# Output product as three f32r products of high and low parts, and feature halves summed on VectorE ahead of the mean and variance products

### Which function is being tuned?

```python
def _layer(x, wqkv, qs, ksc, wo, lg, lb, w1, b1, w2, b2):
    h = shift_token(x)
    q, k, v = jnp.split(h @ wqkv, 3, axis=-1)
    ...                                   # l2norm, rotary, local_attention
    x = x + o @ wo                        # o: 512 tokens x 512, wo: 512 x 256
    h = shift_token(x)
    mu = h.mean(-1, keepdims=True)
    var = h.var(-1, keepdims=True)
    h = (h - mu) / jnp.sqrt(var + 1e-05) * lg + lb
    h = h @ w1 + b1
    a, g = jnp.split(h, 2, axis=-1)
    h = a * jax.nn.gelu(g, approximate=False)
    return x + h @ w2 + b2

s = attn(layernorm(x)); g = silu(two_layers(layernorm(x)))
out = x + s * g
```

### Which lines change?

`wo` is loaded raw and split into a high part (ScalarE copy to f32r) and a low part (VectorE subtraction), once for each layer; the raw copy and the low part share their place. The attention output of each pair of heads, which one ScalarE copy took out of PSUM, now gets its high part by that copy and its low part by a VectorE subtraction that reads PSUM. Each of the 8 f32 output products of a step becomes three f32r products. VectorE adds the two feature halves of h, and later of the squares, so that mean and variance each take one f32 product in place of two. The sum of h is made before the copy of h into dF. The subtraction of the mean moves ahead of the reduction of squares of tile 0, and the ScalarE square ahead of tile 1's evacuations. Two buffers change place (the squares lie in fhi's place, 1/deviation in FW[:, 2]), which frees the room for the low parts.

```diff
...
@@ -74,7 +79,10 @@
         self.wq_lo = sb("wq_lo", [P, KD, 3 * INNER], F32R)
         self.w1_hi = sb("w1_hi", [P, KD, W1T * P], F32R)
         self.w1_lo = sb("w1_lo", [P, KD, W1T * P], F32R)
-        self.wo = sb("wo", [P, INNER // P, D])
+        self.wo_hi = sb("wo_hi", [P, INNER // P, D], F32R)
+        place = up32(nc.sbuf_base)
+        self.wo_lo = sb("wo_lo", [P, INNER // P, D], F32R)
+        self.wo_raw = nc.alloc_sbuf_tensor_at("w_wo_raw", [P, INNER // P, D], F32, offset=place)
         self.w2 = sb("w2", [P, HT, D])
         self.gcol = sb("g", [P, LAYERS, KD])
         self.bcol = sb("b", [P, LAYERS, KD])
...
@@ -102,7 +110,7 @@
             sp.dma_start(stage[:, :, c:c + HREM], w1[:, :, s * HID + HFULL * P:(s + 1) * HID]).then_inc(self.S["w1_in"], 16)
 
     def load_wo(self, sp, layer):
-        sp.dma_start(self.wo[:, :, :], self.io["wo"][layer].rearrange("(k p) n -> p k n", p=P)).then_inc(self.S["wo_in"], 16)
+        sp.dma_start(self.wo_raw[:, :, :], self.io["wo"][layer].rearrange("(k p) n -> p k n", p=P)).then_inc(self.S["wo_in"], 16)
 
     def load_w2(self, sp, layer):
         sp.dma_start(self.w2[:, 0:HFULL, :], self.io["w2"][layer, 0:HFULL * P].rearrange("(k p) n -> p k n", p=P)).then_inc(self.S["w2_in"], 16)
...
@@ -151,6 +159,15 @@
         dve.wait_ge(self.S["w1_hi"], KD * layer + k + 1)
         dve.scalar_tensor_tensor(out=self.w1_lo[:, k, :], in0=stage[:, k, :], scalar=self.gcol[:, layer, k:k + 1],
                                  in1=self.w1_hi[:, k, :].bitcast(F32), op0=ALU.mult, op1=ALU.subtract).then_inc(self.S["w1_lo"], 1)
+
+
+    def high_wo(self, act, layer):
+        act.wait_ge(self.S["wo_in"], 16 * (layer + 1))
+        act.activation(self.wo_hi[:, :, :], self.wo_raw[:, :, :], ACT.Copy).then_inc(self.S["wo_hi"], 1)
+
+    def low_wo(self, dve, layer):
+        dve.wait_ge(self.S["wo_hi"], layer + 1)
+        dve.tensor_tensor(self.wo_lo[:, :, :], self.wo_raw[:, :, :], self.wo_hi[:, :, :].bitcast(F32), ALU.subtract).then_inc(self.S["wo_lo"], 1)
 
 
     def b1_products(self, pe, layer, stage, ps):
...
@@ -383,6 +400,7 @@
                 if not front:
                     for k in range(KD):
                         W.high_w1(act, 0, stage1, k)
+                    W.high_wo(act, 0)
                 if front:
                     qk_evac(i, 0)
                     qk_evac(i, 1)
...
@@ -500,6 +518,7 @@
                         W.low_wqkv(dve, 0, stage_q, k)
                     for k in range(KD):
                         W.low_w1(dve, 0, stage1, k)
+                    W.low_wo(dve, 0)
                     W.b1_columns(dve, 0, psT)
                 if front:
                     rotate(i, 2)
...
@@ -645,10 +664,11 @@
             return outer.enter_context(nc.semaphore("l_" + name))
 
         QKW = 2 * INNER
-        wq_hi, wq_lo, w1_hi, w1_lo, wo, w2 = W.wq_hi, W.wq_lo, W.w1_hi, W.w1_lo, W.wo, W.w2
+        wq_hi, wq_lo, w1_hi, w1_lo, w2 = W.wq_hi, W.wq_lo, W.w1_hi, W.w1_lo, W.w2
         b1col, b2col = W.b1col, W.b2col
         cosT, sinT, maskT = W.cosT, W.sinT, W.maskT
 
+        att_place = up32(nc.sbuf_base)
         att = sb("att", [P, 2, B * TT * D])
 
         def part(half, quarter, quarters=1):
...
@@ -657,7 +677,8 @@
         tmp = part(0, 1).rearrange("p (a c) -> p a c", a=2)
         more = part(1, 3).rearrange("p (a c) -> p a c", a=2)
         sq, t2 = (more[:, 1, :], tmp[:, 0, :]), (tmp[:, 1, :], more[:, 0, :])
-        OT = tmp[:, :, :].rearrange("p a (b c) -> p (a b) c", c=N)
+        OT_hi = nc.alloc_sbuf_tensor_at("l_ot_hi", [P, PAIRS, N], F32R, offset=att_place + 8 * QKW)
+        OT_lo = nc.alloc_sbuf_tensor_at("l_ot_lo", [P, PAIRS, N], F32R, offset=att_place + 7 * 8 * QKW)
         rot = part(1, 0, 2).rearrange("p (a c) -> p a c", a=TT)
         PT = rot[:, 0:2, :]
         Pr = (probs[:, 0, :], probs[:, 1, :], rot[:, 2, :])
...
@@ -667,15 +688,16 @@
         hhi = sb("hhi", [P, KD, N], F32R)
         hlo = sb("hlo", [P, KD, N], F32R)
         ffn_buf = sb("ffn", [P, 6 + HT, N])
+        place = up32(nc.sbuf_base)
+        fhi = sb("fhi", [P, KD, N], F32R)
+        fhi_raw = nc.alloc_sbuf_tensor_at("l_fhi_raw", [P, KD, N], F32, offset=place)
         FW = ffn_buf[:, 0:6, :]
         stage1 = FW[:, :, :].rearrange("p a b -> p (a b)")[:, 0:KD * W1T * P].rearrange("p (k n) -> p k n", k=KD)
-        dF, sqF, G = FW[:, 0:2, :], FW[:, 2:4, :], FW[:, 4:6, :]
-        fhi = sb("fhi", [P, KD, N], F32R)
+        dF, sqF, G, rstdF = FW[:, 0:2, :], fhi_raw[:, :, :], FW[:, 4:6, :], FW[:, 2, :]
         flo = sb("flo", [P, KD, N], F32R)
-        rstdF = sb("rstdF", [P, N])
         U = ffn_buf[:, 6:6 + HT, :]
         QT = part(1, 2).rearrange("p (b c) -> p b c", b=INNER // P)
-        stage = part(1, 2, 2)[:, 0:KD * 3 * INNER].rearrange("p (k n) -> p k n", k=KD)
+        stage = att[:, 1, 3 * QKW:3 * QKW + KD * 3 * INNER].rearrange("p (k n) -> p k n", k=KD)
         KT = part(0, 2).rearrange("p (b c) -> p b c", b=INNER // P)
         V = part(0, 3).rearrange("p (t c) -> p t c", t=TT)
         nb = sb("nb", [P, 3, TT])
...
@@ -819,13 +841,11 @@
                 ge(act, S["lnq_done"], n)
                 act.activation(rn[:, t, :], lnq[:, t, :], ACT.Exp, scale=-0.5).then_inc(S["rn_done"], 1)
 
-            def evacuate(i, t, between=None):
+            def evacuate(i, t):
 
                 square_of(i, t, 0)
                 if t:
                     inverse_norm(i, t - 1)
-                if between:
-                    between()
                 square_of(i, t, 1)
                 ge(act, S["proj_ps"], 3 * (TT * i + t) + 3)
                 act.activation(V[:, t, :], proj_of[(3 * t + 2) % 4], ACT.Copy).then_inc(S["v_sb"], 1)
...
@@ -863,7 +883,7 @@
 
             def o_evac(i, pair):
                 ge(act, S["o_ps"], PAIRS * i + pair + 1)
-                act.activation(OT[:, pair, :], ring[pair % 2][:, :], ACT.Copy).then_inc(S["o_sb"], 1)
+                act.activation(OT_hi[:, pair, :], ring[pair % 2][:, :], ACT.Copy).then_inc(S["o_hi"], 1)
 
             def softmax(i, u):
                 ge(act, S["pT_ps"], UNITS * i + u - 2)
...
@@ -911,7 +931,9 @@
                     return
                 if attn:
                     evacuate(i, 0)
-                    evacuate(i, 1, square if ffn else None)
+                    if ffn:
+                        square()
+                    evacuate(i, 1)
                 if attn and ffn:
                     inverse_deviation()
                 if attn:
...
@@ -928,6 +950,8 @@
                         q_evac(i, j)
                     if attn and j == 1:
                         high((i + 1) % B, i + 2)
+                    if turn and j == TT:
+                        W.high_wo(act, 1)
                 if attn:
                     act.preload_act_table_set(NLE)
                     for u in range(UNITS + 5):
...
@@ -966,9 +990,9 @@
                     for s in range(2):
                         last = dve.tensor_tensor(dst[:, :, s, :], src[:, :, 1 - s, :], tab[:, s, :].unsqueeze(1).broadcast_to([P, HEADS, DH // 2]), ALU.mult)
                     last.then_inc(S["turned"], 1)
-                dve.tensor_reduce(ssq[:, t, 0, :], sq[t % 2].rearrange("p (h d) -> p h d", d=DH), AX.X, ALU.add).then_inc(S["ssq_done"], 1)
                 if between:
                     between()
+                dve.tensor_reduce(ssq[:, t, 0, :], sq[t % 2].rearrange("p (h d) -> p h d", d=DH), AX.X, ALU.add).then_inc(S["ssq_done"], 1)
                 ge(dve, S["ssq_done"], n + 1)
                 dve.tensor_reduce(lnq[:, t, :], ssq[:, t].rearrange("p a c -> p c a"), AX.X, ALU.max).then_inc(S["clamped"], 1)
 
...
@@ -1023,6 +1047,10 @@
                 cols = columns_of(u)
                 dve.tensor_copy(PT[:, 1, cols], psP[:, 512:512 + cols.stop - cols.start]).then_inc(S["pT_sb1"], 1)
 
+            def o_low(i, pair):
+                ge(dve, S["o_hi"], PAIRS * i + pair + 1)
+                dve.tensor_tensor(OT_lo[:, pair, :], ring[pair % 2][:, :], OT_hi[:, pair, :].bitcast(F32), ALU.subtract).then_inc(S["o_lo"], 1)
+
             def k_evac(i, t):
                 ge(dve, S["kT_ps"], TT * i + t + 1)
                 dve.tensor_copy(KT[:, :, t * P:(t + 1) * P], psS[:, 512:1024].rearrange("p (a c) -> p a c", c=P)).then_inc(S["kT_sb"], 1)
...
@@ -1031,10 +1059,15 @@
                 attn, ffn = la is not None, lf is not None
                 turn = attn and ffn and la != lf
                 def less_mean():
+                    ge(dve, S["h_ready"], i)
                     ge(dve, S["mean_ps"], i)
                     for k in range(KD):
                         last = dve.tensor_tensor(dF[:, k], dF[:, k], psF[:, 0:N], ALU.subtract)
                     last.then_inc(S["d_done"], 1)
+
+                def sum_squares():
+                    ge(dve, S["sqF_done"], i)
+                    dve.tensor_tensor(sqF[:, 0, :], sqF[:, 0, :], sqF[:, 1, :], ALU.add).then_inc(S["sq_sum"], 1)
 
                 def normalize():
```

(47 more changed lines are left out.)

### What does the profiler show before the change?

The page is one execution under the profiler, slowest core; times in us unless marked ns, Lnnn a source line. Parts: engine busy times, 40 slices in busy tenths (PEclk is TensorE's granted clock), DMA queues, the critical chain, the costliest instruction groups (busy, mean ns, idle before and its releaser), DMA issues.

```text
span 1547.9 us, 23333 instructions
## 1 busy us (share of the span) xinstructions
PE 1471.8 (95%) x7572; PEld 1020.7 (66%) x7572; DVE 895.6 (58%) x2555; ACT 791.1 (51%) x2073; POOL 637.7 (41%) x424
## 2 busy tenths in 40 slices
PE   3999988999999999999999999999999999999977
PEld 2777766676767676767575766666666666666745
DVE  3677647565656565656565655565655555555635
ACT  1555545464646454645455554646464636464642
POOL 2343326353526253535353534444453535353510
PEclk7999989999999999999999989999999999999998
DMA  6110110000000000000001010000000000000045
GB/s 188 41 54 27 41 64 1 1 1 1 0 0 0 0 0 0 0 0 0 0 1 55 1 55 1 1 0 0 0 0 0 0 0 0 0 0 0 0 141 185
DMA packets 35239, 33.28 MB, mean 21 GB/s; under 512 B 8364, under 2 KB 32896, under 8 KB 35200
## 3 DMA queue, kind: packets, MB, share of 16 engines
q1 hardware_dynamic: 35200, 32.79, 6.6%
HBM read 24.39 MB, written 8.39 MB: 21 GB/s over the span
## 4 chain that ended last, share of the span: by engine, by line
PE 79%; ACT 3%; issue 1%; POOL 1%; DVE 1%; ACTq 0%; POOLq 0%
PE l_psF L1159 9%; PE l_ring L1129 8%; PE l_psP L1129 8%; PE l_psF L1244 7%; PE l_ring L1159 7%; PE l_ring L1227 7%; PE l_ring L1168 6%; PE l_psP L1211 6%; PE l_psS L1168 5%; PE l_psF L1197 4%; PE l_psS L1180 3%; PE l_psS L1197 2%; ACT l_att L875 2%; PE l_psF L1143 2%; PE l_psF L1137 2%
## 5 line engine op out<-in xcount | busy, mean ns | idle before, releaser
L758 POOL TENSOR_TENSOR l_att<-l_att 128x1024 f32<-128x1024 f32 x64 | 153.5, 2398 | 353.5 <-DVE l_att L967 353.5
L796 POOL TENSOR_TENSOR l_att<-l_att,l_rinv 128x1024 f32<-128x1024 f32 x64 | 121.3, 1895 | 84.9 <-DVE l_rinv L1019 84.9
L857 ACT ACTIVATE l_att<-l_psP 128x384 f32<-128x384 f32 (+1 forms) x128 | 70.4, 550 | 164.4 <-PE l_psP L1211 164.4
L1024 DVE COPY l_att<-l_psP 128x384 f32<-128x384 f32 (+1 forms) x128 | 78.8, 615 | 122.1 <-PE l_psP L1211 121.7
L1211 PEld LDWEIGHTS l_psP<-ident,l_att 128*128 128x128 f32 x896 | 100.2, 142 | 50.2 <-issue 45.9
L800 POOL TENSOR_TENSOR l_att<-l_att,l_rinv 128x256 f32<-128x256 f32 x64 | 39.3, 614 | 210.8 <-DVE l_rinv L1019 210.8
L1211 PE MATMUL l_psP<-ident,l_att 128*128 128x128 f32 x896 | 123.8, 279 | 2.1 <-DVE l_att L1024 2.1
L765 POOL TENSOR_TENSOR l_att<-l_att,l_rn 128x1024 f32<-128x1024 f32 x64 | 121.4, 1908 | 0.0
L1244 PE MATMUL l_psF<-l_att,w_wo 128*128 128x512 f32 x256 | 118.5, 606 | 0.0
L875 ACT ACTIVATE l_att<-l_psF,l_nb 128x256 f32<-128x256 f32 x256 | 117.8, 482 | 0.1
L1227 PE MATMUL l_ring<-l_att 128*64 128x256 f32 (+1 forms) x1024 | 111.0, 358 | 4.4 <-issue 2.9
(11 more groups left out here) (171 smaller groups left out, 3695.2 us busy)
## 6 DMA issues: line engine op xcount, KB each, us to landing
a_tables<-in_x SPq DMA_DIRECT2D x8, 512.0 KB, 4.1
scratch_s<-a_o SPq DMA_DIRECT2D x8, 512.0 KB, 3.0
l_att<-in_x SPq DMA_DIRECT2D x8, 512.0 KB, 8.6
l_att<-scratch_s SPq DMA_DIRECT2D x8, 512.0 KB, 9.0
out_dram<-l_att SPq DMA_DIRECT2D x7, 512.0 KB, 7.6
aw_stage<-in_wqkv SPq DMA_DIRECT2D x2, 768.0 KB, 7.3
l_att<-in_wqkv SPq DMA_DIRECT2D x2, 768.0 KB, 5.2
w_w<-in_w SPq DMA_DIRECT2D x2, 640.0 KB
```

Source lines behind the costliest of these rows:

```text
L758: pool.tensor_tensor(rot[:, t, :], rot[:, t, :], t2[t % 2], ALU.add).then_inc(S["added"], 1)
L796: pool.tensor_tensor(pr, pr, along(inv, 2 * P), ALU.mult).then_inc(S["p_done"], 1)
```

### What were the times without the change?

| what | value |
|---|---|
| time, median of 3 runs | 1547.39 us (1547.02 to 1549.28) |
| the profiled execution, its own time / its span | 1549.65 us / 1547.9 us |
| mean granted TensorE clock | 0.98 of full speed |
| TensorE matmul busy | 1471.8 us (95%) |
| VectorE busy | 895.6 us (58%) |
| ScalarE busy | 791.1 us (51%) |
| GpSimd busy | 637.7 us (41%) |
| share of TensorE in the chain that ended last | 79% |
| output product, L1244 | 256 instructions, 118.5 us busy |
| mean, L1137 / variance, L1143 | 64 instructions each, 30.1 us / 30.2 us busy |

### What was predicted before the run?

The prediction took TensorE to bound the kernel where the change acts: 1547.4 us, less about 51 us of output, mean and variance products, plus 6 us of waits and wo splitting, gives 1502 us, range 1494 to 1514 us.

### Faster or slower?

Change in run time: -2.5%.

The changed kernel takes 1509.28 us (median, 1508.91 to 1509.55) against 1547.97 us for the kernel before on the same chip: a ratio of 0.9749, with a 95% interval of 0.9732 to 0.9766, or 38.7 us less. The forecast was 1502 us with a range of 1494 to 1514 us. The profiled execution has a span of 1507.6 us (before 1547.9 us), and the mean granted clock is 0.983 (before 0.980).

A forecast was written before the change was run, and what follows sets the result against it.

The forecast's parts named there:

- TensorE bounds the steps: Whole kernel: TensorE is busy 95% of the span, so its time taken out of a step should come off the end.
- Each f32 product of 128x512 costs 0.86 to 0.89 us, each f32r product 0.23 us: TensorE products: output saves 0.19 us for each of 8 products in 16 steps, 24 us; mean and variance 28 us.
- A wait of 0.2 to 0.7 us a step ahead of the hidden tiles, 6 us in all: Ahead of hidden tiles or inside projections: TensorE waits for the normalized input's chain; 6 us includes the splitting of wo.
- The splitting of wo was put into the same 6 us, and VectorE's low parts into its idle time: Splitting wo shares the 6 us of waits; VectorE's four low parts, 0.7 us each, fall in softmax-stage idle time.
- The strongest way to the other side: VectorE's queue delays normalization, each of 16 steps waits 3.5 us, 56 us given back: 1552 us; slower by over 0.2%: 0.03.

### Why was the prediction right, and where it was off?

The main cause of the measured 38.7 us is less TensorE time on an engine that is busy 95% of the span: of a step of 79.24 us the change takes 2.94 us out of TensorE's own work, in the steps in which attention and feed-forward part both run, and nothing on the way turns into a new wait, but for three: 1.0 us at the end of the step ahead of the change of layer, 1.3 us in the step of that change, and the wait for VectorE's addition in the last step, which cost about 4 us. With the mean and variance part alone the kernel took 1526.0 us and a step 77.58 us; with the output part alone it took 1530.19 us and a step 77.99 us; and with the mean and the variance product each issued twice in the changed kernel, 26.8 us came back (1536.03 us). The gains of the two parts alone add up to 38.8 us.

**TensorE bounds the steps.** Right. What was taken off TensorE came off the step in full but for 0.05 us, which goes among the hidden tiles.

**Each f32 product of 128x512 costs 0.86 to 0.89 us, each f32r product 0.23 us.** The mechanism was right, the f32 product a little oversized where the output products were reckoned, at 0.89 us. In the trace before it shows as two MATMUL that start 0.429 us apart, so it costs 0.86 us; six of them read as 5.35 us mostly because the modelled end of the last hangs over. The f32r products start 0.233 us apart on average, three take 0.70 us, and eight such exchanges give 8 x 0.16 = 1.3 us a step, where the prediction had 8 x 0.19. The run with the output part alone shows 1.25 us, in 16 steps 20 us where the prediction had 24. Mean and variance give 1.66 to 1.69 us a step, 27 us in all, where the prediction had 28. Together 47 us for 51 (the prediction's own terms add up to 52).

The Trainium skill, "FP8 and Floating Point Precision", section "TensorE Precision Notes", has true FP32 as four passes through the array. The trace nearly agrees: 0.86 to 0.233 us is 3.7 to 1. If an f32r product is one such pass, which is an estimate from that page, three of them cost three quarters of one f32 product; here they cost 81%.

**A wait of 0.2 to 0.7 us a step ahead of the hidden tiles, 6 us in all.** This step of the prediction failed. The reading was that the low part of the normalized input ends just as the projection ends, hence VectorE's chain before it must be just in time, and VectorE got two more additions. The low part was indeed just in time, in every step with both parts, and still is: it ends 0.05 us ahead of the first hidden product in the trace before and in the trace after (551.47 and 551.52 us; 539.11 and 539.16 us). But it wasn't VectorE that set it. ScalarE makes the high part only behind the copy of V of projection tile 2, which stands in its queue ahead and waits for TensorE; from there 0.5 us of the copy, 1.05 us of the high part and 2.4 us of GpSimd's low part always end together with projection tile 3. When TensorE comes 2.1 us earlier (the prediction had 1.7 us), all of that comes 2.1 us earlier. Normalization on VectorE ended 2.0 us before it was wanted in the old kernel and ends 1.2 us before it now: the two additions used up slack, and no time was given back there.

**The splitting of wo was put into the same 6 us, and VectorE's low parts into its idle time.** About right. The low parts of the attention output take VectorE 43.9 us in all, and in all steps but one they delay nothing. In the step ahead of the change of layer the low part of the next projection weights ends later, behind one more of them in the queue: TensorE waits 1.0 us for it, and that step gained 1.83 us in place of 2.94. In the step of the change the low part of the second wo (1.16 us on VectorE) stands ahead of the first masking of the scores, and TensorE waits 1.3 us for the softmax. Both waits are there with the output part alone, and neither with the mean and variance part alone. Together they are 2.3 us.

**The last step was left out of the sum.** This is the second miss, and the larger one in the measured time. There VectorE's additions of the squares' halves stood in the queue behind a combination of x and s that waits for a load. The variance product waited 6.8 us for it (1.6 us before, for the square), and the chain from variance to hidden tiles, which nothing covers in the last step, started that much later. With the addition put one place ahead, between the two combinations, the kernel took 1505.23 us: about 4 us back.

The two profiled executions, whose spans differ by 40.3 us, give the account. Up to the first projection product of the second step 1.4 us are gained, in the 14 steps from there 40.3 us, in the fifteenth 2.3 us up to the start of its last run of output products. From there to the end 3.8 us are lost, though TensorE's work alone is 2.5 us shorter (0.9 us of the output product, 1.7 us of mean and variance, less rounding). So the last stretch falls 6.3 us short of its TensorE work. Of these, 4.4 us came back with the addition moved. The other 1.9 us lie in the same chain: the addition itself is 0.7 us that no engine covers, and the variance product ran at a granted clock of 0.50 behind its wait, so that one product took as long as the two before, at 1.00.

47 us of TensorE work, less 6.3 us in the last stretch, 1.0 us and 1.3 us around the change of layer, is 38.4 us; the medians differ by 38.7 us. The profiled spans differ by more partly because of the clock: in the step of the change of layer the mean granted clock was 0.942 before and 0.960 after, and the kernel with the addition moved, which has the same instructions in that step, took 84.01 us for it at 0.980 and not 85.57. The forecast had 51 less 6. About 2 of its 6 us came, at the splitting of wo and of the weights; it looked for the rest ahead of the hidden tiles, where nothing was given back, and did not see the last step. That the sizes are alike is chance.

**The strongest way to the other side** was that the chain to normalization would move back by 3.5 us a step. It moved forward: normalization ends 13.8 us behind the step's first projection product, 15.1 us before. That is 1.3 us earlier, where the prediction had 0.4 us: the mean's smaller product and the shorter end of the output product came through in full.

### What carries over to other kernels?

- A value that arrives "just in time" in every step may be tied to the engine that waits for it: look at what stands ahead of its producer in that engine's queue before taking its chain for the tight one. If that is itself released by the bottleneck, the chain moves with it, and its true slack is further up.
- Price a product by the distance from start to start, not by busy time or by the length of a merged row: the modelled end makes short runs look dear.
- Walk through the first and the last pass of a pipeline on their own. An instruction that is harmless in the loop can stand there behind a wait for a load, and in the last pass nothing covers it.

### What did the runs show of the hardware?

- The first f32r product behind an f32 product shows 0.79 us and the next one starts 0.63 us later (530.83, 531.46), as if a change of type cost 0.4 us. It doesn't: it is recorded 0.03 us behind the start of the last f32 half, and 0.03 + 0.63 us is just one half of 0.43 and one f32r product of 0.23. Where an f32r product comes before, as at the end of the step in the trace after, the row reads 0.40 and the gap is 0.23.
- The variance product of the last step ran at a granted clock of 0.50 (1.2 GHz) in the four kernels in which TensorE had waited for it for 2.4, 4.6, 6.5 and 6.8 us, and at 1.00 (2.4 GHz) in the two in which it had waited 1.6 us. At 0.50 the row of one f32 product (two MATMUL) is 2.07 to 2.08 us long, at 1.00 the row of two such products is 1.98 us. In these runs the loss of the wait was followed by a second one, in the product behind it.
- A VectorE subtraction of 128x512 with one operand in PSUM took 0.69 us, and an addition of two 128x512 halves in SBUF 0.68 us: the place of the operand made no difference that shows.
